# Attention for four sequences on one Trainium2 core: the causal mask of the transposed scores as a GpSimd select on the exponentials, and the value products of a step behind the next step's scores

**Trace summary.** One profiled execution on the slowest core, in us unless ns is written; L12 is line 12 of the kernel. 1 busy time (PEld: TensorE's weight loads), 2 busy tenths in 40 slices (PEclk: granted clock), 3 DMA queues, 4 the chain that ended last, 5 costly groups with the idle time before them and its releaser, 6 DMA issues.

```text
span 557.4 us, 8666 instructions
## 1 busy us (share of the span) xinstructions
PE 470.2 (84%) x3072; PEld 340.8 (61%) x3072; DVE 405.6 (73%) x1010; ACT 214.3 (38%) x446; POOL 272.1 (49%) x187
## 2 busy tenths in 40 slices
PE   1685678999999999898999999999999968789245
PEld 1684646685866777667675867575868634346123
DVE  4989496766759476888885678888747666863796
ACT  3422145555354525353434443444342333232200
POOL 3167045547382846393918283857463832211160
PEclk9997778999999999999999999999999988789758
DMA  8205142413264030313472221214431313003001
GB/s 290 98 2 155 39 102 85 101 43 88 65 195 103 19 93 22 75 42 76 109 220 53 61 54 45 70 44 129 133 77 37 79 43 88 22 21 95 1 0 75
DMA packets 30251, 43.86 MB, mean 79 GB/s; under 512 B 7297, under 2 KB 10753, under 8 KB 30209
## 3 DMA queue, kind: packets, MB, share of 16 engines
q1 hardware_dynamic: 28112, 40.04, 26.9%
q10 hardware_dynamic: 2096, 3.28, 1.8%
HBM read 13.80 MB, written 4.19 MB: 32 GB/s over the span
## 4 chain that ended last, share of the span: by engine, by line
PE 63%; DVE 24%; ACT 4%; DMA 2%; SPq 2%; issue 2%; POOL 1%; DVEq 0%; ACTq 0%
PE gp L383 7%; DVE sp L793 7%; PE pv L455 6%; PE gp L384 6%; PE gp L385 6%; PE sp L411 6%; PE dn L455 6%; PE tp L435 5%; PE tp L430 4%; ACT prob L627 3%; SPq L284 2%; PE tp L396 2%; DVE ln_st L744 2%; DVE qkT_lo L782 2%; DVE scl L822 1%
## 5 line engine op out<-in xcount | busy, mean ns | idle before, releaser
L793 DVE CUSTOM_DVE_ANT_0 sp<-sp,mask_q 128x128 f32<-128x128 f32 (+3 forms) x256 | 121.5, 511 | 57.6 <-PE sp L411 55.6
L627 ACT ACTIVATE prob<-tp 128x512 f32<-128x512 f32 x160 | 87.8, 601 | 77.4 <-PE tp L435 74.1
L383 PE MATMUL gp<-wqkv_hi,hT_hi 128*128 128x384 f32 x256 | 92.9, 363 | 11.5 <-DVE wffn_lo L891 6.3
L411 PE MATMUL sp<-k_stack,q_stack 96*128 96x128 f32 (+3 forms) x256 | 79.8, 365 | 16.2 <-DVE rowmax L793 10.7
L384 PE MATMUL gp<-wqkv_lo,hT_hi 128*128 128x384 f32 x256 | 88.7, 347 | 0.0
L385 PE MATMUL gp<-wqkv_hi,hT_lo 128*128 128x384 f32 x256 | 88.4, 345 | 0.0
L1009 POOL TENSOR_TENSOR ss<-ss,half_neg 128x32 f32<-128x32 f32 x16 | 87.4, 5460 | 0.7 <-DVE ss L770 0.5
L1019 POOL TENSOR_TENSOR rot<-qk,rope_c 128x512 f32<-128x512 f32 x32 | 40.4, 1283 | 91.3 <-ACT qk L607 90.0
L435 PE MATMUL tp<-q_stack,k_stack 97*128 97x512 f32 (+3 forms) x256 | 74.1, 373 | 0.0
L411 PEld LDWEIGHTS sp<-k_stack,q_stack 96*128 96x128 f32 x256 | 45.7, 197 | 34.0 <-DVE rowmax L793 26.8
L607 ACT COPY qk<-gp 128x256 f32<-128x256 f32 x64 | 23.9, 373 | 109.8 <-PE gp L385 104.8
(11 more groups left out here) (153 smaller groups left out, 814.8 us busy)
## 6 DMA issues: line engine op xcount, KB each, us to landing
q_stack<-qkT_hi SPq DMA_DIRECT2D x128, 64.0 KB, 2.0
k_stack<-qkT_hi SPq DMA_DIRECT2D x128, 64.0 KB, 2.0
q_stack<-qkT_lo SPq DMA_DIRECT2D x64, 64.0 KB, 2.0
k_stack<-qkT_lo SPq DMA_DIRECT2D x64, 64.0 KB, 2.0
x<-in_L_attn_x SPq DMA_DIRECT2D x4, 1024.0 KB, 5.7
out<-x SPq DMA_DIRECT2D x16, 256.0 KB, 2.0
xh<-in_L_attn_x ACTq DMA_DIRECT2D x3, 1024.0 KB, 6.6
prob<-in_L_attn_w_qkv SPq DMA_DIRECT2D x3, 576.0 KB, 7.3
```

What stands on the lines that cost most here:

```text
L383: pe.matmul(dst, a_hi[:, i, :], w_hi[:, i], start=(i == 0), stop=False)
L411: mm = pe.matmul(bank[:, lo:lo + width], q_st[:, j, t * P:(t + 1) * P], k_st[:, j, 0:width], start=(i == 0), stop=True, skip_group_check=True)
L627: act.activation(prob[:, v, :], tp[v % 2][:], ACT.Exp, scale=SM_SCALE).then_inc(s_exp, 1)
L793: ins = dve.tensor_tensor_reduce(out=src, in0=src, in1=mask_q[:, N - w:N], scale=1.0, scalar=NEG, op0=ALU.add, op1=ALU.max, accum_out=m[:, ...
```

**Old kernel.**

| | before |
|---|---|
| median of 3 runs | 560.57 us (559.93 to 561.76) |
| profiled execution, its own time | 559.38 us |
| its span | 557.4 us |
| PE busy | 470.2 us (84%) |
| DVE busy | 405.6 us (73%) |
| ACT busy | 214.3 us (38%) |
| POOL busy | 272.1 us (49%) |
| mask products L430 (PE) | 160, 42.9 us busy, mean 268 ns |
| exponentials L627 (ACT) | 160, 87.8 us busy, mean 601 ns |
| chain that ended last | PE 63%, DVE 24%, ACT 4% |
| granted TensorE clock, mean | 0.939 |

**Computes.**

```python
scores = jnp.einsum('bhqd,bhkd->bhqk', q, k) / np.sqrt(HD)
scores = jnp.where(mask[None, None, :, :], scores, NEG)      # mask: q_idx >= k_idx
attn = jax.nn.softmax(scores, axis=-1)
out = jnp.einsum('bhqk,bhkd->bhqd', attn, v)
...
x = x + _L0_attn_ref(_layernorm(x, axis=-1), ...)
x = x + _L0_ffn_ref(_layernorm(x, axis=-1), L0_ffn_weight)
```

**Modification.** The mask products and the use of `mask_q` for them go. Instead GpSimd runs ten `affine_select` in place on `prob` per step, one for each unit, that put zero above the diagonal in the one or two 128-column blocks of the unit which lie on it. They stand in GpSimd's order behind `head_norm(s + 2)` and ahead of `att_lo(s - 1)` (for hg > 0). `attend` waits for them. All three chunks of step s now come after the score phase of step s + 1: chunk 0 before its transposed scores, chunks 1 and 2 behind its first two units, and for hg = 0 all three before.

```diff
--- before.py
+++ after.py
@@ -44,6 +44,7 @@
             + [[(j, 1, 0), (j, 3, N - P)] for j in range(HG)]
             + [[(j, 2, 0), (j + 1, 2, N // 2)] for j in (0, 2)])
 NST = len(ST_UNITS)
+PV_CHUNKS = (range(0, 4), range(4, 8), range(8, NST))
 STACKS = 6 * HG
 QC = 8
 QC_V = 6
@@ -202,6 +203,7 @@
         s_m = sem("shift_loaded")
         s_T = sem("t_scores_done")
         s_exp = sem("exp_done")
+        s_sel = sem("exp_masked")
         s_pv = sem("pv_done")
         s_dt = sem("den_transposed")
         s_dr = sem("den_reciprocal")
@@ -426,37 +428,32 @@
                     pe.wait_ge(s_exp, NST * s + v - 1)
                 bank = tp[v % 2]
                 q_st, k_st = q_stack[0:SHIFT_ROW + 1, hg % 2], k_stack[0:SHIFT_ROW + 1, hg % 2]
-                n, step = len(ST_UNITS[v]), max(1, ST_UNITS[v][-1][2] // P)
-                pe.matmul(bank[:].rearrange("p (a n) -> p a n", n=P)[:, 0:(n - 1) * step + 1:step, :],
-                          mask_q[:, N - P:N], ident_bf[:].unsqueeze(1).to_broadcast([P, n, P]), start=True, stop=False,
-                          skip_group_check=True)
-                for j, kt, lo in ST_UNITS[v]:
+                for n, (j, kt, lo) in enumerate(ST_UNITS[v]):
                     width = N - kt * P
                     mm = pe.matmul(bank[:, lo:lo + width], k_st[:, j, kt * P:(kt + 1) * P],
-                                   q_st[:, j, kt * P:N], start=False, stop=True,
+                                   q_st[:, j, kt * P:N], start=(n == 0), stop=True,
                                    skip_group_check=True)
                 mm.then_inc(s_T, 1)
 
-            def attend(s, hg, units, need, first_chunk, last_chunk, sums=(False, True)):
-
-                pe.wait_ge(s_exp, NST * s + need)
-                if first_chunk and not (isinstance(s, int) and s == 0):
+            def attend(s, hg, units):
+
+                pe.wait_ge(s_sel, NST * s + units[-1] + 1)
+                if units[0] == 0 and s > 0:
                     pe.wait_ge(s_att, s)
                 by_kt = {}
                 for u in units:
                     for j, kt, lo in ST_UNITS[u]:
                         by_kt.setdefault(kt, []).append((u, j, lo))
-                for sum_only in sums:
+                for sum_only in (False, True):
                     dst = dn if sum_only else pv
                     for n, (kt, parts) in enumerate(by_kt.items()):
                         for u, j, lo in parts:
                             c = slice(j * HD, (j + 1) * HD)
                             lhs = ones[:] if sum_only else v[:, hg, kt, j * HD:(j + 1) * HD]
                             mm = pe.matmul(dst[c, kt * P:N], lhs, prob[:, u, lo:lo + N - kt * P],
-                                           start=(kt == 0), stop=(last_chunk and n == len(by_kt) - 1),
+                                           start=(kt == 0), stop=(units[-1] == NST - 1 and n == len(by_kt) - 1),
                                            skip_group_check=True)
-                if True in sums:
-                    mm.then_inc(s_pv, 1)
+                mm.then_inc(s_pv, 1)
 
             def out_proj(p, t, s):
                 if t == 0:
@@ -538,15 +535,15 @@
                             transpose_max(s, hg)
                     if not (first and hg == 0):
 
-                        attend(s - 1, (hg - 1) % G, range(4, 8), 8, False, False)
-                        attend(s - 1, (hg - 1) % G, range(8, 10), 10, False, True)
+                        for units in PV_CHUNKS if hg == 0 else PV_CHUNKS[:1]:
+                            attend(s - 1, (hg - 1) % G, units)
                     for k in range(5):
                         slot_work(b, hg, k, first, last)
                         t_scores(s, hg, 2 * k, more1)
                         t_scores(s, hg, 2 * k + 1, more1)
-                        if k == 2:
-                            attend(s, hg, range(0, 4), 4, True, False, (False,))
-                    attend(s, hg, range(0, 4), 4, False, False, (True,))
+                        if k == 0 and hg > 0:
+                            for units in PV_CHUNKS[1:]:
+                                attend(s - 1, hg - 1, units)
 
             pe.wait_ge(s_ident, 1)
             for t in range(TT):
@@ -566,8 +563,8 @@
             pe.wait_ge(s_const, 1)
             batches(pe, body)
             last = G * B - 1
-            attend(last, 3, range(4, 8), 8, False, False)
-            attend(last, 3, range(8, 10), 10, False, True)
+            for units in PV_CHUNKS:
+                attend(last, 3, units)
             banks_free(last)
             pe.wait_ge(s_acc, summed(G * TT * (B - 1)))
             for groups in (range(G - 1), range(G - 1, G)):
@@ -1040,6 +1037,14 @@
                 pool.wait_ge(s_att_hi, s + 1)
                 pool.tensor_tensor(attT_lo[:, hg, :], att[:], f(attT_hi[:, hg, :]), ALU.subtract).then_inc(s_att_lo, 1)
 
+            def select(s, v):
+
+                n, step = len(ST_UNITS[v]), max(1, ST_UNITS[v][-1][2] // P)
+                blocks = prob[:, v, :].rearrange("p (a n) -> p a n", n=P)[:, 0:(n - 1) * step + 1:step, :]
+                pool.wait_ge(s_exp, NST * s + v + 1)
+                pool.affine_select(blocks, blocks, pattern=[[0, n], [1, P]], compare_op=ALU.is_ge, fill=0.0,
+                                   base=0, channel_multiplier=-1).then_inc(s_sel, 1)
+
             def ln_power(b):
                 pool.wait_ge(s_var, b + 1)
                 power(ln_rs[:], ln_var[:], s_rs)
@@ -1067,6 +1072,8 @@
                         sin_part(pool, s + 2)
                     if not (last and hg >= 2):
                         head_norm(s + 2)
+                    for v in range(NST):
+                        select(s, v)
                     if hg > 0:
                         att_lo(s - 1, (hg - 1) % G)
```

**Predicted.** TensorE was taken to pace the second phase with slot work, ScalarE without. Gains of 3, 3 and 1.5 us against losses of 1.5, 4.5 and 2.5 us summed to +1 us: 561.5 us, no change, between 553 and 569.

**After the run.** Slower: a run takes 3.8% more time than it did.

The changed kernel takes 582.69 us (median), against 560.51 us for the kernel before: ratio 1.0375, 95% interval 1.034 to 1.0409. It is slower by about 22 us; the forecast was 561.5 us, no change, within 553 to 569. One of the four executions of the changed kernel, and one of the four (the profiled one) of its variant without selects, took 592 us at a lower granted clock (0.884), and the ratios leave these two out.

The account below looks back on a forecast made before the run.

Parts of the forecast that it names:

- its sum for hg 2 and 3: Six hg 2 and 3 steps: half a microsecond gained each, with value products ending about 3 us later; -3 us.
- the strongest way to a slower end: Late normalisation pushes row maxima 1 us in every slot-work step, selects nearer 1 us each: 570 us; slower overall 0.40.
- the 3 us of gain in the three later hg 1 steps: Second phases of the three later hg 1 steps, mask products removed from TensorE's path: -3 us.
- The 1.5 us of gain in the first sequence: The four steps of the first batch: a better cover of the exponentials, -1.5 us.
- a shift on VectorE that would wait for GpSimd's power: Middle of the hg 2 score phase: selects delay the power by about 1.5 us, three times; +4.5 us.
- small overlaps: Selects behind the last exponentials and small VectorE instructions overlapping with GpSimd: +2.5 us.
- The wait for the output projection: hg 0: all 2 us of chunk 0 precede the wait, which one half filled for nothing before; +1.5 us, three steps.

**Why the prediction was wrong.**

The change takes 160 small mask products off TensorE, lets GpSimd zero the same blocks after the exponential, and moves all value products of a step behind the next step's score phase. A step serves one of four head groups, hg 0 to 3, and its second phase runs from the transposed row maxima to the next step. The forecast was no change, 561.5 us; it measured 582.7 us against 560.5.

**The main cause is the new order of the value products.** With the mask products kept and no selects at all, the moved value products alone took 579.6 us, ratio 1.0314 (1.0254 to 1.0374), 16.8 us more than the kernel before beside it. Part of this is a lower clock, but not all: in four steps in a row in which all three kernels had full clock, 115.9 us before became 120.3 with the new order alone and 119.7 in the changed kernel. Moving only chunk 0 (the value products of units 0 to 3) to the head of the next second phase made 117.7 us of 115.9 in four such steps, and 571.0 us in all (ratio 1.0168); putting chunks 1 and 2 (units 4 to 9) behind two units of scores as well brings the rest. In the steps with the quantised product (hg 2 and 3) VectorE, not TensorE, bounds the second phase as soon as its normalisation is late: it runs normalisation, four scaled sums, the rotary sum and four more sums in order, and TensorE may not begin the next step's projections before the last of them has freed its bank. From the start of normalisation to the next projection it is 10.2 us in the four kernels below where TensorE waited:

| kernel, a step of hg 2 or 3 | normalisation starts | next step starts | difference |
|---|---|---|---|
| before | 4.1 | 14.8 | 10.7 (TensorE itself the limit) |
| chunk 0 in the score phase, chunks 1 and 2 right behind it | 4.05 | 14.25 | 10.2 |
| only chunk 0 moved | 5.3 | 15.5 | 10.2 |
| changed | 6.3 | 16.5 | 10.2 |
| new order, mask products kept | 6.5 | 16.7 | 10.2 |

(Microseconds from the transposition of the row maxima, read from the timelines.) In the old place, half of them in the middle of the second phase and half at its end, the 2 us of chunk 0 ran while VectorE worked through this row, so they were nearly free; the kernel had only 0.5 us more TensorE work than the row needs. Moved ahead of it, they cost their time. In the hg 1 steps of the two middle sequences, where the output projection also lies between, normalisation starts at 8.9 us instead of 4.1, and the phase grew from 18.1 to 19.1 us.

**The step of the prediction that failed first** is its sum for hg 2 and 3: it saw that value products would end 3 us later (2.2 us as measured) and that normalisation and sums move along, and still booked a gain of half a microsecond for each of the six steps. At full clock the second phases grew from 15.4 to 17.1 us, a loss of 1.7 us each. What it missed was to follow VectorE's row of work to its end and compare it with TensorE's. It had named this as the strongest way to a slower end, at 1 us a step and 570 us; with hg 2 and 3 at 1.7 it was mis-sized as well. Likewise, of the 3 us of gain in the three later hg 1 steps, two were a loss of 1 us each and the last a gain of 0.2. The 1.5 us of gain in the first sequence, by a better cover of the exponentials, came only with the mask products kept: its four steps took 98.6 us for 100.7 so, and 102.5 in the changed kernel, where the clock was low in parts of them.

**The clock was not in the sum at all.** Leaving the mask out altogether in the old order, with 160 products fewer and nothing added, took 566.7 us, ratio 1.0089 (1.0057 to 1.0121). At full clock its later steps were 0.1 to 0.3 us shorter than before in hg 2 and 3, where the forecast gave half a microsecond, and 0.4 to 0.7 us in hg 1, where it gave 1 us. But from the second step to the fourteenth (the middle) TensorE's granted clock was 1.00 throughout in the kernel before, and without the mask products it fell to 1.2 GHz in three places between 110 and 192 us: the hg 2 step of the first sequence, at 0.86, took 25.2 us instead of 22.8. There TensorE only waits for exponentials between short products, and it waits more without the mask products, 10.5 us in 28 waits over the run for 7.8 in 24. In all, three kernels without mask products had their first fall of the clock in the middle at 110 or 139 us, and of four with them none fell before 186 us. The low clock can account for up to 8.6 us of the run without the mask, so at most about 5 us were won beside it (357.2 us for the middle of the kernel before, 360.4 - 8.6 = 351.8 without the mask). With mask products kept and the order new, the first sequence stayed at 1.00 from its second step on, but the clock fell later, at 339, 401 and 425 us, the first two at the head of a step. In the changed kernel low clock makes up at most 11.8 of the 16.9 us that the middle lost (374.1 for 357.2 us). The Trainium skill, page "TensorE: Matmul & The Clock Gate", section "HAM oscillation — how this bites in real kernels", describes kernels whose array drops to half clock in a wait for DMA and then starts its next stretch of work at that rate; this case's trace agrees: 0.52 us for a projection product in place of 0.34, at the head of a step, though the waits ahead of it are for exponentials here and short (0.2 to 0.5 us). Which of the engine's gaps lets the clock fall was not tried one by one.

**The selects were not the cost.** The prediction gave them 7 us: 4.5 us for a shift on VectorE that would wait for GpSimd's power in the hg 2 score phase, and 2.5 us for small overlaps. One select costs 0.29 or 0.41 us, 3.3 us a step where 4 to 5 were estimated, and 53 us of GpSimd in all. But in the two middle sequences the shift waited 0.22 us for 0.14 before, and the hg 2 score phase took 13.4 us before and after. Only in the last sequence did it wait longer (2.1 us for 0.6), and with no selects and the same order it waited 1.8 us there too. The changed kernel without its selects took 586.4 us, no less than with them, and where both had full clock a stretch of nearly two steps took 43.81 us without and 43.84 with them.

**The wait for the output projection** in hg 0 steps, booked as a loss of 1.5 us for three, was no loss in the one that ran at full clock: 9.9 us from the row maxima to the projection in place of 9.7, and the step's second phase is 0.6 us shorter (17.2 for 17.85), as the half of chunk 0 that makes the softmax denominators no longer ends it. The other two had low clock in them and took longer (18.5 for 17.9, and 18.5 for 16.8); with the mask products kept, the first of them ran at full clock too, in 17.25 us. What the prediction missed at the other end is the tail: for the last step nothing follows, so chunk 0 lies openly before the last normalisation, which starts 21.7 us after the row maxima instead of 18.4. Of the 22.5 us by which the profiled execution grew, 5.6 lie in the last two steps.

What stays open: how the roughly 22 us divide exactly between order and clock, since the new waits and the low clock come together (order alone: up to 6.8 us of the middle's 13.9). In the changed kernel the seven steps 5 to 11, all at full clock, lost 8.5 us; the five steps 1 to 4 and 12, with low clock in each of them, lost 8.6 (counted from step 0). Why the new order alone lets the clock fall from 339 us on was not found. Taking the mask off TensorE on top of the new order adds 3 us by medians (582.7 for 579.6), and the intervals of these two overlap. And the parts do not add: with chunk 0 in its old place and only chunks 1 and 2 moved behind two units of scores the kernel took 591.2 us (ratio 1.0544), slower than with all three moved. TensorE then waits openly for the row maxima (11.7 us for 3.2), which is only a part of these 30 us.

**What to carry to other kernels.**

Before moving work of one engine, follow the in-order row of the engine that it feeds to that row's end, and compare it with the work left on the first one: here VectorE's row was only 0.5 us shorter than TensorE's, so most of the time by which VectorE started later was paid (0.7 of 1.2 us, then 1.7 of 2.2), and work that seems to stand in the way may be the filler. Price the removal of small products by start-to-start times at full clock, and then ask whether they lie in a phase that another engine paces; there they cost little, and taking them out can let the clock fall: here the run without them was 0.9% slower. A free place in another phase is no place if a handshake of two engines runs through it, as moving chunk 0 into the score phase showed (+2.1 us for 2 us of work).

**What the runs showed of the hardware that I had not expected.**

Removing 160 mask products with 42.9 us of recorded time, and moving the value products, left TensorE's busy time where it was, 471.0 us for 470.2. The recorded times of the mask products overlap those of the score products behind them: at full clock, over four steps, TensorE's busy time fell by 3.0 us only (110.5 to 107.5). Over the whole run the lower clock (0.939 to 0.911) gave that back. With the mask products taken out and nothing else changed, the granted clock went to 0.915 and the kernel became 0.9% slower. A select of two blocks on GpSimd takes 406 ns for 256 columns where one of 128 takes 292 ns, so by these two about 0.9 ns a column and 0.18 us fixed.
